# Masks formed among the key pairs, later weight loads, and another order of gathers and rotations in a conditioned transformer block

**Profiler page.** The page is one execution under the profiler, slowest core; times in us unless marked ns, Lnnn a source line. Parts: engine busy times, 40 slices in busy tenths (PEclk is TensorE's granted clock), DMA queues, the critical chain, the costliest instruction groups (busy, mean ns, idle before and its releaser), DMA issues.

```text
span 435.2 us, 9095 instructions
## 1 busy us (share of the span) xinstructions
PE 394.2 (91%) x3601; PEld 310.8 (71%) x3601; DVE 248.2 (57%) x540; ACT 197.4 (45%) x578; POOL 170.4 (39%) x165
## 2 busy tenths in 40 slices
PE   5799987789889999988999999899999996999994
PEld 4477766566567877777887878678878775788872
DVE  5458789489658656656644635585354343433332
ACT  1245457656636454464526454565364462222121
POOL 4777205776675586557543355451000000000000
PEclk9689999899999999999999999999999998899999
DMA  5738586222211221232221202021000000100001
GB/s 150 227 105 276 187 272 176 58 68 72 74 40 55 81 56 52 59 88 67 81 63 42 62 25 68 22 90 47 17 0 2 2 2 0 50 1 2 0 0 48
DMA packets 21622, 30.28 MB, mean 70 GB/s; under 512 B 8084, under 2 KB 16860, under 8 KB 21580
## 3 DMA queue, kind: packets, MB, share of 16 engines
q1 hardware_dynamic: 13664, 15.91, 11.9%
q0 software_dynamic: 7456, 12.97, 10.5%
q10 hardware_dynamic: 460, 0.83, 0.5%
HBM read 31.29 MB, written 4.85 MB: 83 GB/s over the span
## 4 chain that ended last, share of the span: by engine, by line
PE 70%; DVE 13%; issue 6%; DMA 5%; ACT 3%; POOL 2%; DVEq 0%; SPq 0%; POOLq 0%
PE PS L1378 16%; PE PS L1379 15%; PE PS L1380 15%; PE PS L1171 8%; PE PS L1371 3%; DVE PEXP L989 3%; PE PS L1318 3%; PE PS L1227 3%; PE PS L1362 2%; PE PS L1214 2%; PE PS L1364 1%; DMA k_new<-KVN 1%; DMA WSEL<-in_layers,SIDX 1%; PE PS L1179 1%; DMA WRAW<-in_wmlp 1%
## 5 line engine op out<-in xcount | busy, mean ns | idle before, releaser
L422 POOL DMA_INDIRECT KV<-k_new,NIDX x64 | 70.9, 1107 | 72.8 <-DMA KV<-in_kvpool,OIDX 31.9
L414 POOL DMA_INDIRECT KV<-in_kvpool,OIDX x64 | 65.5, 1023 | 39.0 <-PE PS L1364 20.7
L1378 PE MATMUL PS<-XH,WH 128*128 128x512 f32 x144 | 59.7, 415 | 1.9 <-DVE GA L1027 0.7
L1027 DVE SCALAR_TENSOR_TENSOR GA<-TH,PS 128x512 f32<-128x512 f32 x32 | 22.0, 687 | 64.1 <-ACT TH L586 64.1
L1380 PE MATMUL PS<-XH,WR 128*128 128x512 f32 x144 | 56.8, 394 | 0.0
L1379 PE MATMUL PS<-XR,WH 128*128 128x512 f32 x144 | 56.7, 394 | 0.0
L550 ACT ACTIVATE PEXP<-PS,NMX 128x160 f32<-128x160 f32 x128 | 48.7, 402 | 13.3 <-DVE NMX L978 13.3
L586 ACT ACTIVATE TH<-PS 128x512 f32<-128x512 f32 x32 | 19.2, 598 | 60.6 <-PE PS L1380 60.6
L592 ACT ACTIVATE HH<-HF 128x512 fp32r<-128x512 f32 x32 | 20.2, 632 | 56.4 <-DVE HF L1034 56.4
L1378 PE MATMUL PS<-HH,WH 128*128 128x512 f32 x96 | 39.1, 408 | 3.7 <-DVE HR L1040 3.7
L1379 PE MATMUL PS<-HR,WH 128*128 128x512 f32 x96 | 37.7, 392 | 0.0
(11 more groups left out here) (197 smaller groups left out, 796.7 us busy)
## 6 DMA issues: line engine op xcount, KB each, us to landing
WRAW<-in_wmlp SPq DMA_DIRECT2D x6, 576.0 KB, 5.6
MASK<-keys_seen SPq DMA_DIRECT2D x64, 40.0 KB
X<-in_x SPq DMA_DIRECT2D x4, 512.0 KB, 4.8
k_new<-KVN SPq DMA_DIRECT2D x8, 256.0 KB, 3.0
out<-QT SPq DMA_DIRECT2D x8, 256.0 KB, 2.3
KV<-k_new,NIDX POOLq DMA_INDIRECT x80, 2.7
KV<-in_kvpool,OIDX POOLq DMA_INDIRECT x64, 2.9
WRAW<-in_wmlp SPq DMA_DIRECT2D x1, 832.0 KB, 6.1
```

The lines of the kernel that those rows point to most:

```text
L414: g.indirect_dma_start(KV0[k % SQ][:, j, :], None, kvpool, bass.IndirectOffsetOnAxis(OIDX[:, QB * k + j:QB * k + j + 1], 0)).then_inc(s_ol ...
L422: g.indirect_dma_start(KV0[k % SQ][:, j, :], None, knew, bass.IndirectOffsetOnAxis(NIDX[:, QB * k + j:QB * k + j + 1], 0), bounds_check=NT ...
L1027: v.scalar_tensor_tensor(GA[:], TH[:], 1.0, PS[:, 0, :], ALU.add, ALU.mult).then_inc(s_ga, 1)
L1378: mm(o, wh, high, start=start, stop=False)
```

**Timings so far.**

- median of 3 runs: 438.49 us (437.58 to 443.17)
- profiled execution: 437.34 us, span 435.2 us
- TensorE busy: 394.2 us (91%)
- VectorE, ScalarE, GpSimd busy: 248.2, 197.4, 170.4 us
- chain that ended last: TensorE 70%, VectorE 13%, issue 6%, DMA 5%
- first mask store issued, first mask load issued: 67.30 us, 73.03 us
- issue of the four mask stores, SyncE: 2.31 us
- first gather of new rows on GpSimd: 68.20 us
- first matmul of the first tile's attention: 78.15 us

**Computes.**

```python
x = x + L0(x, subject)        # a 32x32 matrix of the subject over the token axis, plus bias
x = x + L1(x, subject)        # a second such matrix
# L2: attention with a paged cache
q, k, v = rope(rms(x @ Wq)), rope(rms(x @ Wk)), x @ Wv
k_blocks, v_blocks = scatter of the new k, v at block_tables[pos // 16], pos % 16
allowed = (kpos <= pos) & (kpos > pos - 128)
x = x + softmax(q k^T * scale, where allowed) v @ Wo
# L3: gated MLP, each weight with a low-rank adapter of the subject
h = silu(gate(x)) * up(x);  x = x + down(h)
```

**Modification.** VectorE forms the masks in three groups: masks 0 to 3 behind the scaling of key pair 2, masks 4 to 7 behind that of pair 3, and 8 to 15 behind that of pair 4. Pair 3 is scaled before the owners of rows are found. The masks' tile takes the place of the query rotations' tiles, so the first rotation waits for the mask stores. SyncE stores the masks between the stores of key pairs 6 and 7. Weight pieces 0 to 3 are still loaded behind the stores of rows; pieces 4 to 7 are loaded behind the masks of tiles 0 and 1. GpSimd gathers four tiles' subject matrices, not two, ahead of the windows, and the load of the query and key weights waits for the second pair of them. ScalarE splits each piece one step later, and takes the second root and the change to the exponential's table between the first tile's keys and its exponentials. The rotations of query tiles 2 and 4 move: 2 into the query stage, 4 behind the last of the first four tiles, with the second reciprocal.

```diff
+        SEEN = sb("SEEN", [P, NQ, KEYS], BF16, place=shared)
         QR = [sb(f"QR_{i}", [P, H, HD]) for i in range(SQ)]
-        SEEN = sb("SEEN", [P, NQ, KEYS], BF16, place=seen_at)
...
-                    sp.wait_ge(s_wsel[0], 32)
+                    sp.wait_ge(s_wsel[1], 32)
                     sp.dma_start(WQKV[:], wqkv).then_inc(s_wqkv, 16)
...
                 sp.dma_start(knew[pair_tokens(p), :]..., KVN[p % 3][:]).then_inc(s_kst[p % 3], 16)
-                sp.dma_start(WRAW[:, piece(p)], wmlp[:, piece(p)]).then_inc(s_raw[p], 16)
-            sp.wait_ge(s_seen, 1)
-            for b in range(QB):
-                sp.dma_start(seen[:, :, b, :]..., SEEN[T * b:T * b + T, :, :]).then_inc(s_kvd, 16)
+                if p < NF // 2:
+                    sp.dma_start(WRAW[:, piece(p)], wmlp[:, piece(p)]).then_inc(s_raw[p], 16)
+                if p == NPAIR - 2:
+                    sp.wait_ge(s_seen, 1)
+                    for b in range(QB):
+                        sp.dma_start(seen[:, :, b, :]..., SEEN[T * b:T * b + T, :, :]).then_inc(s_kvd, 16)
             sp.wait_ge(s_kvd, 16 * QB)
             mask_rows(0)
             mask_rows(1)
+            for i in range(NF // 2, NF):
+                sp.dma_start(WRAW[:, piece(i)], wmlp[:, piece(i)]).then_inc(s_raw[i], 16)
...
-            subject(0)
-            subject(1)
+            for n in range(SQ):
+                subject(n)
             window_blocks()
-            for n in range(2, NQ):
+            for n in range(SQ, NQ):
                 subject(n)
...  ScalarE
-                if p > 3:
-                    high_piece(p - 4)
+                if p > 4:
+                    high_piece(p - 5)
...
                 if p in (3, 5):
-                    high_piece(NF // 2 + p // 4)
-            q_root(SQ, NQ, NPAIR)
-            a.activation(WARM[:], cc(C_EPS), ACT.Exp)
...
             keys_t(0)
+            q_root(SQ, NQ, NPAIR)
+            a.activation(WARM[:], cc(C_EPS), ACT.Exp)
+            exps(0)
             last_values(0)
-            exps(0)
...  (pieces 5, 6 and 7 one step later, piece 7 in the first MLP pass)
...  VectorE
             keys_scaled(2)
+            dve.wait_ge(s_win, 16)
+            masks(0, 4)
             keys_rotated(4)
+            keys_scaled(3)
+            masks(4, 8)
             owners()
-            keys_scaled(3)
             keys_rotated(5)
             keys_scaled(4)
+            masks(8, NQ)
             keys_rotated(6)
...
-            for k in range(NQ):
-                m = v.scalar_tensor_tensor(SEEN[:, k, :], WINDOWS[:, 0, :], FIRST[:, k:k + 1], WINDOWS[:, 1, :], ALU.subtract, ALU.min)
-            m.then_inc(s_seen, 1)
...  rope_q
+                if k == 0:
+                    dve.wait_ge(s_kvd, 16 * QB)
...
             rope_q(1)
-            for p in range(4, NPAIR):
-                q_sum(p)
-            q_inverse(SQ, NQ, 2)
+            q_sum(4)
+            q_sum(5)
+            rope_q(2)
+            q_sum(6)
+            q_sum(7)
...
             keys_t(1)
-            rope_q(2)
             normalise(0)
...
             add_attention(1)
-            rope_q(4)
             normalise(2)
...
             rest_x(SQ - 1, SQ - 1, 1, 2)
+            q_inverse(SQ, NQ, 2)
+            dve.wait_ge(s_riq, 2)
+            rope_q(4)
             rope_q(5)
             rest_piece(2)
```

More of the change, by code:

```diff
@@ L256, in build @@
         RINV = sb("RINV", [P, 2, 2 * QB])
-        seen_at = at[0]
         PE_ = [sb(f"PEXP_{i}", [P, 2, QB, KEYS]) for i in range(2)]
-        SEEN = sb("SEEN", [P, NQ, KEYS], BF16, place=seen_at)
         PR1 = sb("PR1", [P, 2, QB, T])
@@ L370, in _ @@
                 sp.dma_start(knew[pair_tokens(p), :].rearrange("(t p) c -> p t c", p=P), KVN[p % 3][:]).then_inc(s_kst[p % 3], 16)
-                sp.dma_start(WRAW[:, piece(p)], wmlp[:, piece(p)]).then_inc(s_raw[p], 16)
-            sp.wait_ge(s_seen, 1)
-            for b in range(QB):
-                sp.dma_start(seen[:, :, b, :].rearrange("k t r -> t k r"), SEEN[T * b:T * b + T, :, :]).then_inc(s_kvd, 16)
+                if p < NF // 2:
[3 more added lines that the diff above has]
+                    for b in range(QB):
+                        sp.dma_start(seen[:, :, b, :].rearrange("k t r -> t k r"), SEEN[T * b:T * b + T, :, :]).then_inc(s_kvd, 16)
             sp.wait_ge(s_kvd, 16 * QB)
@@ L524, in _ @@
                 if p in (3, 5):
-                    high_piece(NF // 2 + p // 4)
-            q_root(SQ, NQ, NPAIR)
-            a.activation(WARM[:], cc(C_EPS), ACT.Exp)
+                    high_piece(NF // 2 - 1 + p // 4)
             def keys_t(k):
@@ L615, in _ @@
             last_values(3)
-            high_piece(NF - 2)
+            high_piece(NF - 3)
             act.wait_ge(s_x3, SQ - 1)
@@ L622, in _ @@
             high_x(SQ - 1, SQ - 1, 1)
-            high_piece(NF - 1)
+            high_piece(NF - 2)
             for S in range(1, NSUP):
@@ L643, in _ @@
                     high_h(M, 2)
+                    high_piece(NF - 1)
                 else:
@@ L885, in new_rows, with masks @@
                 v.scalar_tensor_tensor(NIDX[:], own, -1.0, NONE_[:], ALU.add, ALU.add).then_inc(s_nidx, 1)
+            def masks(lo, hi):
+                for k in range(lo, hi):
+                    m = v.scalar_tensor_tensor(SEEN[:, k, :], WINDOWS[:, 0, :], FIRST[:, k:k + 1], WINDOWS[:, 1, :], ALU.subtract, ALU.min)
+                if hi == NQ:
+                    m.then_inc(s_seen, 1)
             second_layers(4)
@@ L913, in _ @@
             rope_tables(TCQ, TSQ, 0, s_tcq)
-            dve.wait_ge(s_win, 16)
-            for k in range(NQ):
-                m = v.scalar_tensor_tensor(SEEN[:, k, :], WINDOWS[:, 0, :], FIRST[:, k:k + 1], WINDOWS[:, 1, :], ALU.subtract, ALU.min)
-            m.then_inc(s_seen, 1)
             def q_sum(p):
```

**After the run.** The kernel now needs 1.8% more time.

The changed kernel takes 447.53 us in the median (444.75 to 447.84), the kernel before beside it 438.82 us. The ratio is 1.018 with a 95% interval of 1.014 to 1.023: about 8 us slower. The prediction was 440.0 us with a range to 443.5 us, so the time lies outside it, on the side that was forecast. The profiled execution has a span of 446.0 us against 435.2 us, 10.8 us more; the two also differ in their mean granted clock, 0.960 against 0.976.

The account below looks back on a forecast made before the run. Before the first feed-forward pass a chain of waits, no single engine, was taken to bound the kernel; from 130 us TensorE. Terms summed to about plus 3 us, taken as plus 1.5, giving 440.0 us, range 435.0 to 443.5 us.

Parts of the forecast that it names:

- The direction: Whole kernel: slower by 1.5 us, at 440.0 us; chance 0.94 within 2%, 0.03 for slower by over 2%.
- the late rotation: Ahead of the adapter product TensorE waits for: a 0.75 us reciprocal and a rotation add 2.4 us, less what is hidden.
- The start: Subject gathers: second pair some 4 us earlier, third still at about 18 us because loads meet it; plus 0.5 us.
- Masks among the keys: Key stage: masks of 4.81 us move into VectorE's gaps; the last rows come some 0.7 us later.
- their stores behind pair 6: Last store of rows, behind four mask stores (issue 2.31 us), lands at about the same time; GpSimd starts as before.
- First tiles: Attention of first four tiles: two rotations leaving VectorE's chain gain 0.8 us; weight piece 4 holding ScalarE costs 0.8 us.
- The sum: Whole kernel: 0.5 - 0.8 + 0.8 + 2.4 is about plus 3 us, taken as plus 1.5 us.

**Why the prediction was wrong.**

The cause of the loss is two parts of the change that have nothing to do with the masks or the MLP's weight pieces. The second reciprocal and one query rotation were put ahead of the adapter product, a product on VectorE for which TensorE waits; moved alone in the kernel before, they cost about 4 us (443.33 us, ratio 1.009, 1.005 to 1.014). The new start, four subject gathers and not two ahead of the windows and the weight load behind the second pair of them, costs about 2 us alone (440.75 us, ratio 1.004, 1.000 to 1.009). With both put back the rest of the change is within 3 us of the kernel before (439.96 us, ratio 1.003, 1.000 to 1.006). The three sum to 7 us (4.0, 1.9 and 1.3 us of 439) of the 8 us measured, which the intervals allow. Put back singly in the changed kernel, the rotation returns 5.5 us and the start 3.5 us, the latter with a wide interval.

- **The direction and the late rotation: right, the size too small.** The prediction priced a reciprocal of 0.75 us and a rotation of 1.65 us ahead of the adapter product at 2.4 us, less what is hidden. In the trace the product's delay grew from 6.4 us (the addition just ahead) to 9.0 us, 2.6 us, and TensorE's wait for it from 0.6 to 3.2 us. As a term on the trace it was right. In the measured times the move costs 4.0 us (2.2 to 5.9) alone, and 5.5 us come back when it is undone. At 4.0 us for 0.01, some 0.8 us of the 4.0 go with the lower mean clock of those executions (0.972 against 0.974). A fall of the granted clock right behind the wait is one candidate for the excess: it came in three of the five profiles in which the wait stood open, to 0.50, and in none in which the wait was filled or the rotation had its old place. But with the wait filled by 13 filler matmuls the kernel still took 1.018 times the time before (1.012 to 1.025). Why it costs more than 2.6 us is not settled; the interval includes that value near its lower end.

- **The start: the direction was right, the term was too small.** The prediction took the gather of the third pair of tiles' subject matrices to land at its old time because it kept its place, and counted 0.5 us. It landed 1.4 us later (VectorE took it up at 19.66 us, before at 18.26 us). It was issued 0.35 us later, at 12.59 us, and took 7.05 us, where before it had taken 6.0 us, also beside loads. The weight and input loads now start at 10.56 us and not at 8.07 us, 2.0 us ahead of it and no longer 4.2 us; the quickest subject gather of the kernel before lands in 2.3 us. That the loads are the reason is argued from these times; the load's wait alone was not tried. The Trainium skill says, in "DMA: Bandwidth & Descriptors", section "Queues, rings and completion order", that each DMA engine goes round the queues that have work, packet by packet; the 2.3 and 7.05 us agree with a gather sharing engines with loads. The second pair, 5 us earlier, gained nothing: nothing that it releases was ahead of the third. With first keys that took 3.78 us and not 3.34 us, the owner rows came 2.2 us later on TensorE, about what the new start costs alone.

- **The low clock of the start: time to be won, but not time that the change lost.** TensorE waited 2.85 and 1.08 us for the third and fourth pair of subject matrices, and the keys of the first pair of tiles took 3.78 us at a granted clock of 0.50 (the low level, 1.2 GHz), where later pairs took 1.99 us at 1.00 (2.4 GHz). With 39 filler matmuls in these pauses the first keys took 2.00 us, the mean clock of an execution rose from 0.963 to 0.978 and the time fell from 1.018 to 1.011 of the time before. The Trainium skill puts it so in "TensorE: Matmul & The Clock Gate", section "Part 1: The HAM clock gate (the "warmup" mystery)": "the default state is throttled, and activity releases the throttle"; this run agrees. But the kernel before paused too, 3.22 us for the second pair, and in both profiles the clock from 8 to 28 us was 0.74 in the mean. With the old order of gathers put back the first keys still took 3.78 us. So by the clock of the start the change added some 0.4 us in these profiles, by which its first keys were slower. Whether the same filling would win as much in the kernel before was not tried.

- **Masks among the keys, and their stores behind pair 6: right in what they add, but GpSimd did not start as before.** The prediction put the masks into VectorE's gaps, the last rows 0.7 us later, and GpSimd's start where it was. The last keys were scaled 5.0 us later, while pair 5's keys had come 5.2 us later from TensorE: the masks' 4.81 us added nothing to that. The last store was issued 2.1 us after its rows were ready, behind the mask stores, but landed in 3.69 us against 5.92 us, so GpSimd began 4.8 us later, no more than the keys.

- **First tiles: nothing in sum was forecast, 1.6 us were lost in the profile.** The prediction set a gain of 0.8 us for two rotations off VectorE against a loss of 0.8 us for a weight piece that holds ScalarE. ScalarE did wait 3.02 us for that piece, but the first tile was held by its own last gather, 6.25 us to landing while the weight pieces loaded: from GpSimd's start to the first transposes it took 1.8 us longer. By the fourth tile 0.2 us of that had been won back. With the start and the late rotation put back, the stretch from GpSimd's start to the fourth tile's addition took 49.9 us as in the kernel before, against 51.5 us, so masks and later loads alone did not bring this loss.

- **The sum.** The terms came to plus 3 us, and this was halved to 1.5 us on the hope that some of the start might be won. No row supported that halving; the start lost. Even plus 3 us would have missed: the late rotation and the start, 2.9 us in the sum, measured 5.9 us alone, and the clock was in no term. The lower mean clock goes with about 4 of the 8 us (0.974 to 0.963, at 4.0 us for 0.01). That is another way to divide the same 8 us, not a fourth part beside the three above.

What stays open: how much of the lower mean clock each part brings. The late rotation alone had a mean of 0.972 and the start alone 0.975, near the 0.974 of before. The four versions at 0.963 to 0.967, of four to six executions each, all have the late rotation beside another part; the three with the rotation in its old place stand at 0.972 to 0.975, and the changed kernel with the pauses of its start filled at 0.978. So the low clock goes with the rotation and another part together, by a way that no run here isolates. The fall at 48 to 54 us in the profiled execution does not explain the loss by itself: it stands, in part at least, in the profile of every version but the kernel before, also in that of the version at a ratio of 1.003.

**What to carry to other kernels.**

Work moved out of one place lands in another: before moving an instruction, look at what is released right behind its new place. Here VectorE waited 2.2 us just ahead of the fourth tile's attention, where a rotation of 1.65 us might have gone (not tried); behind it, TensorE waited for the very next product. An earlier start of one gather bought nothing here, because the next one that the same engine needs landed later. And before a loss is put down to a low clock, look whether the kernel before has the same low clock in that stretch.

**What the runs showed of the hardware.**

Executions of one kernel spread with the granted clock: the kernel before took 434.8 us at a mean clock of 0.983 and 441.5 us at 0.967. So a fall of the clock in the trace of one execution, here 3 us at 48 us, need not be what made a change slower: the version at a ratio of 1.003 shows it too. One and the same wait of 3.2 us was followed by a fall to 0.50 in three of five profiles and by none in two. Filling a pause helped at the start (mean clock 0.963 to 0.978) and not measurably at the adapter product (0.966): a pause that could be filled was not by itself a sign of time to be won.
